# Column sums of the second ternary weight: three GpSimd additions and four products of ones in place of sixteen products

### What does this kernel compute?

```python
def ternarize_weights(w):
    gamma = jnp.mean(jnp.abs(w))
    return jnp.sign(jnp.round(w / (gamma + EPS))) * gamma

def bitlinear(x, w):
    xn = layer_norm(x)
    x_hat = xn + stop_gradient(absmax_quant(xn) - xn)
    w_hat = w + stop_gradient(ternarize_weights(w) - w)
    return jnp.einsum('bsd,od->bso', x_hat, w_hat)
...
h = bitlinear(x, w_fc)          # 512 -> 2048
h = gelu(h, approximate=False)
h = bitlinear(h, w_proj)        # 2048 -> 512
...
x = x + 0.5 * ffn(layernorm(x))
x = x + attn(layernorm(x), W, b)
x = x + 0.5 * ffn(layernorm(x))
```

### What does the change do?

Each of the four parts of `wp` is 128 partitions x 4 blocks x 512 elements. GpSimd adds parts 0 and 1, then part 2, then part 3, into a fp16 tile `tsum16` of the same shape, which lies in the first half of `Gacc`. TensorE sums the four blocks of `tsum16` with products of ones after the last step of tile 0, instead of the sixteen of `wp` ahead of the first product of step 15.

```diff
+        tsum16 = Gacc[:, 0:2, :].rearrange("p c d -> p (c d)").bitcast(F16).rearrange("p (c d) -> p c d", d=D)
...
             pool.wait_ge(tern_p, 4)
+            for j in range(1, 4):
+                if j > 1:
+                    pool.wait_ge(tsum_added, j - 1)
+                tt(tsum16, tsum16 if j > 1 else wp[:, 0:4, :], wp[:, 4 * j:4 * j + 4, :], ALU.add, saturate=False
+                   ).then_inc(tsum_added, 1)
             nc.gpsimd.memset(hlA[:, 0, :, D:D + 2], 1.0).then_inc(one_set, 1)
...
                 if b == 6:
                     pe.wait_ge(scal, 6)
-                if b == 15:
-                    pe.wait_ge(tern_p, 4)
-                    for c in range(FB):
-                        last = nc.tensor.matmul(HG[:], ones16[:], wp[:, c, :], start=(c == 0),
-                                                stop=(c == FB - 1))
-                    last.then_inc(tsum_ready, 1)
 
             tile(0, False, False, first)
+            pe.wait_ge(tsum_added, 3)
+            for c in range(4):
+                last = nc.tensor.matmul(HG[:], ones16[:], tsum16[:, c, :], start=(c == 0), stop=(c == 3))
+            last.then_inc(tsum_ready, 1)
```

More of the change, by code:

```diff
@@ L242, in macaron_kernel @@
         tsum_ready, tsum_saved = sem("tsum_ready"), sem("tsum_saved")
+        tsum_added = sem("tsum_added")
         u_chain, u_scale, u_hi, u_lo = (sem(n) for n in ("u_chain", "u_scale", "u_hi", "u_lo"))
```

### Where does the old version spend its time?

How to read it: one execution, slowest core, us unless ns; L and a number is a source line. 1 busy time by engine, 2 the same in 40 slices (tenths; PEclk the granted TensorE clock), 3 DMA queues, 4 the chain that set the end, 5 groups by cost and what they waited for, 6 DMA issues and landing times.

```text
span 1046.6 us, 16829 instructions
## 1 busy us (share of the span) xinstructions
PE 1021.1 (98%) x5178; PEld 483.5 (46%) x5178; DVE 791.9 (76%) x1423; ACT 745.5 (71%) x1633; POOL 432.5 (41%) x1118
## 2 busy tenths in 40 slices
PE   3999999999999999999999999999999999999998
PEld 1444544445454455544544544454444444444443
DVE  7989787887868678888688785788766767766645
ACT  6876787786868656687587685565877767766875
POOL 1537556463627336444173133254422334333310
PEclk9999999999999999999999999999999999999999
DMA  9675868588657757666557587576566767755764
GB/s 361 121 135 114 177 121 166 94 157 164 132 111 140 143 98 150 105 113 117 95 110 123 92 159 113 122 164 129 114 137 124 142 130 131 148 104 111 139 128 111
DMA packets 436777, 139.80 MB, mean 134 GB/s; under 512 B 425936, under 2 KB 425936, under 8 KB 436176
## 3 DMA queue, kind: packets, MB, share of 16 engines
q1 hardware_dynamic: 430560, 123.00, 61.0%
q0 software_dynamic: 4576, 15.73, 6.0%
q10 hardware_dynamic: 1552, 0.01, 0.1%
HBM read 25.17 MB, written 8.39 MB: 32 GB/s over the span
## 4 chain that ended last, share of the span: by engine, by line
PE 81%; DVE 6%; DMA 4%; POOL 3%; issue 3%; ACT 1%; SPq 1%; DVEq 0%; POOLq 0%; ACTq 0%
PE A L647 35%; PE H L596 17%; PE HY L596 8%; PE S L691 7%; PE HG L596 4%; PE S L665 3%; PE H L588 2%; DMA Gacc<-WT 2%; DMA X<-wfT 1%; PE SQ L665 1%; PE SQ L762 1%; DVE scratch L1305 1%; DVE scratch L1144 1%; DVE X L1152 1%; ACT xT L976 1%
## 5 line engine op out<-in xcount | busy, mean ns | idle before, releaser
L647 PE MATMUL A<-wp,scratch 128*128 128x512 fp8e4 x1984 | 468.1, 379 | 0.8 <-DVE X L1152 0.5
L647 PEld LDWEIGHTS A<-wp,scratch 128*128 128x128 f16 x1984 | 193.6, 98 | 236.2 <-issue 2.2
L1144 DVE SCALAR_TENSOR_TENSOR scratch<-scratch,kap 128x512 f16<-128x512 f32 x256 | 191.1, 747 | 102.7 <-ACT scratch L896 101.5
L596 PE MATMUL H<-wf,xT 128*128 128x512 fp8e4 x960 | 227.3, 379 | 2.2 <-DMA xT<-scratch 1.0
L896 ACT ACTIVATE scratch<-scratch,kap 128x512 f16<-128x512 f32 x256 | 184.8, 722 | 8.3
L903 ACT ACTIVATE scratch<-scratch 128x512 fp8e4<-128x512 f32 x256 | 157.5, 615 | 0.0
L596 PEld LDWEIGHTS H<-wf,xT 128*128 128x128 f16 x960 | 92.7, 98 | 111.8 <-DVE HG L1132 3.3
L596 PE MATMUL HY<-wf,xT 128*128 128x512 fp8e4 x480 | 123.2, 379 | 0.0
L479 POOL TENSOR_TENSOR g_half<-g_tot 128x8 f32<-128x8 f32 x31 | 9.1, 295 | 271.3 <-ACT scratch L903 271.3
L888 ACT ACTIVATE scratch<-scratch,hscale 128x512 f32<-128x512 f32 x60 | 43.3, 721 | 107.5 <-DVE scratch L1138 107.4
L888 ACT ACTIVATE scratch<-HY,hscale 128x512 f32<-128x512 f32 x60 | 41.0, 683 | 79.2 <-PE HY L596 79.2
(11 more groups left out here) (270 smaller groups left out, 1486.1 us busy)
## 6 DMA issues: line engine op xcount, KB each, us to landing
out<-X SPq DMA_DIRECT2D x32, 256.0 KB, 2.5
X<-x POOLq DMA_DIRECT2D x14, 512.0 KB, 5.0
X<-wfT SPq DMA_DIRECT2D x4, 1024.0 KB, 9.7
scratch<-scratch SPq DMA_TRANSPOSE x256, 3.2
qT<-WT POOLq DMA_DIRECT2D x12, 256.0 KB, 3.9
Gacc<-WT POOLq DMA_DIRECT2D x12, 256.0 KB, 3.9
X<-wpT SPq DMA_DIRECT2D x2, 1024.0 KB, 15.8
scratch<-wpT SPq DMA_DIRECT2D x2, 1024.0 KB, 20.1
```

What stands on the lines that cost most here:

```text
L596: last = nc.tensor.matmul(dst[:], xT_block(G // 2, rows, h, c), wf[:, G % 2, block, c, :], start=start and c == 0 and h == 0, stop=False, ...
L647: last = nc.tensor.matmul(A_of(u)[:], GT[:, Q % T_RING, 4 * h + f, :], wp[:, 4 * j + f, :], start=(first and f == 0 and h == 0), stop=(las ...
L1144: V.scalar_tensor_tensor(g[:, D:2 * D], gf[:, Q % G_RING, :], kap[:, 0:1], g[:, 0:D], ALU.mult, ALU.subtract).then_inc(lo_done, 1)
```

### How long did it take before?

| what | before |
|---|---|
| median of 3 runs | 1047.08 us |
| the profiled execution: time, span of the trace | 1048.39 us, 1046.6 us |
| PE (TensorE matmul) busy | 1021.1 us, 98% |
| DVE (VectorE) busy | 791.9 us, 76% |
| ACT (ScalarE) busy | 745.5 us, 71% |
| POOL (GpSimd) busy | 432.5 us, 41% |
| chain that ended last, share of PE | 81% |
| granted TensorE clock | 1.0 of full speed |

### Did it help?

The edit cost 0.93% of the run time.

The kernel became slower: 1057.85 us against 1048.37 us, medians of 6 runs each on the same chip, ratio 1.0093 with a 95% interval of 1.0072 to 1.0115. The prediction was 1058 us.

What follows compares the result with a forecast made beforehand. The prediction named TensorE as setting the end, with VectorE full until its seed at 83.57 us. It added 11 us of VectorE delay to 1047 us, the 2.6 us saving vanishing in TensorE's wait: 1058 us, range 1049 to 1062.

Steps and rivals of the forecast that it cites:

- The price of the additions: GpSimd, from about 65.0 us: 4.1 us per addition of 2048 elements, between 2.7 and 5.5 us; 12.3 us for three.
- The hold: VectorE, from 65 us to its seed at 83.57 us: the additions delay its operations, moving the seed by nearly 12 us.
- a guess from the other direction: End of tile 0: long GpSimd additions hold VectorE up in turn, one VectorE operation getting in between two of them.
- The rule: Two-input work on GpSimd and VectorE excludes each other, read from a tiny GpSimd operation at 55.89 us taking 2.10 us.
- The move of the end: Seed at 83.57 us moves by nearly 12 us, TensorE has no later slack: 11 us added to 1047 us.
- One step: End of tile 0: TensorE runs without a gap and sets the end, so twelve fewer products take 2.6 us off it.
- the case that the additions do not hold VectorE: Additions run at the cast's rate, end by 73 us, most of the saving stays: 1045 us; any faster result had chance 0.10.

### Why was the prediction right, and where a step of it was off?

The main cause: the long GpSimd additions shut VectorE's two-input operations out, for 10.7 us in all, at a place where VectorE has no idle time and TensorE waits for what it makes: the seed, a sum that VectorE writes into TensorE's bank `HG`. With the additions alone, TensorE's old products back and no wait for a sum anywhere, the kernel took 1059.66 us against 1048.12 us (ratio 1.0114, 1.0099 to 1.0129). With the products alone and no addition it took 1047.76 us (0.9994, 0.9983 to 1.0006). So the additions alone make the whole loss, and taking the new wait of TensorE away gives nothing back.

The price of the additions was taken as 4.1 us each, 12.3 us for three, between the rate of a cast and twice that. They took 4.19 us for the first and 8.93 us for the other two, 13.1 us: a little more than taken. The Trainium skill, GPSIMD Engine Reference, section 3.1, gives 4497 ns for an addition of 2048 float32 elements per partition; these, on fp8 and fp16, come close to it (4.16 to 4.69 us).

The hold was shorter than the additions: 3.57, 3.64 and 3.50 us, 10.7 us of the 13.1 us. The prediction set the two nearly equal, so a price on the low side and a hold taken as the whole of it partly made up for each other.

That the additions hold VectorE up in turn, with one VectorE operation getting in between two of them, was a guess from the other direction: before the change a tiny GpSimd operation had been held for 2.10 us by a VectorE operation. It proved right. Three VectorE operations that take 0.75, 1.21 and 1.23 us elsewhere in the same trace took 4.32, 4.85 and 4.73 us. The rule was put as two-input work on both engines excluding each other, and that was too narrow on one side: one-input copies on GpSimd, 2.47 us each, stretched the same three operations to 2.38, 2.90 and 2.79 us and the kernel to 1052.7 us. The Trainium skill, SBUF — State Buffer, section "Who interferes with whom", states the wider rule: a VectorE instruction with two SBUF inputs contends with a GpSimd instruction that reads SBUF; the lock on the port pair that the two share is exclusive, and the order of issue decides who blocks. These rows agree: copies with one input lengthened VectorE's two-input operations too.

The move of the end was taken as nearly the whole hold, 11 us, because VectorE is full until that seed and TensorE has no slack behind it. The hold was 10.7 us, the seed came 10.70 us late (94.27 against 83.57 us), TensorE's product behind it 10.69 us late, of which 0.56 us came back at the next seed, and the medians differ by 9.5 us. That the forecast of 1058 us lies 0.15 us from the median of 1057.85 us is in part luck: it added 11 us, 1.5 us more than measured, to 1047 us for the kernel before, which took 1048.37 us in the runs measured beside the change. With one addition in place of three the seed was 3.53 us late and the kernel 3.1 us slower (1051.19 against 1048.12 us): the loss follows the number of additions, without any wait for sums.

One step failed, though the forecast did not hang on it. The prediction began by calling TensorE the engine that sets the end here, counted 2.6 us as saved, and gave 1045 us for the case that the additions do not hold VectorE; only its sum let the 2.6 us vanish. The saving is worth almost nothing: with the four products and no addition TensorE idles 0.52 us for transposed activations and 1.89 us at the seed, the time is that of before within the noise, and the trace keeps 0.6 us. TensorE is busy 98% of the whole span, but at the end of tile 0 VectorE sets when it goes on, so the best case of the change lay near no change, not at 1045 us. The wait at 84.31 us in the profile before, behind the seed that ends at 84.25 us, was the sign of it: the prediction had TensorE run without a gap there, but it idled 0.2 us for the seed.

TensorE's waiting is also dearer than its length. Late in its wait of 6.16 us the granted clock fell, and it was at the full level again from 88 us, after TensorE had gone on at 84.17 us, as the windows of the changed kernel show (TensorE's granted clock is the number ahead of the last two):

```profile
60.00:72.00 12.00, 12.00 (x57) 5.36 (x55) 10.84 (x7) 10.74 (x27) 6.79 (x2) 1.00 0.72 148
72.00:78.00 6.00, 0.23 (x2) 0.00 (x0) 5.96 (x2) 0.68 (x3) 5.92 (x2) 0.97 0.22 15
78.00:82.00 4.00, 1.89 (x4) 0.44 (x4) 4.00 (x5) 0.00 (x0) 3.75 (x7) 0.50 0.13 26
82.00:88.00 6.00, 3.83 (x10) 1.39 (x11) 5.93 (x8) 0.22 (x1) 5.33 (x9) 0.51 0.72 135
88.00:92.00 4.00, 4.00 (x20) 1.79 (x19) 3.90 (x8) 2.06 (x4) 3.46 (x8) 1.00 0.35 66
```

At 0.50, the lower level of 1.2 GHz, four products took 1.86 us where four took 1.03 us before this stretch and after it. In the changed kernel this cost nothing beyond what the late seed cost, since TensorE still waited 0.22 us for the seed; with one addition in place of three TensorE came to its product 0.55 us after the seed's end.

### What carries over to other kernels?

Before work is moved to an engine that looks idle, look at whose operations its own will shut out: a long elementwise operation on GpSimd costs VectorE most of its length where VectorE has two-input work queued (3.6 of 4.2 us for one addition, 4.9 of 7.4 us for three copies), and the profile here books that as VectorE's busy time, not as a wait. Before matmuls are taken out, follow the next wait of TensorE behind them: if another engine ends it, the time saved mostly lengthens that wait, however high TensorE's share of the span is (here 2.4 of 2.6 us). When a loss has two candidate causes in one stretch, run each half of the change alone.

### What did the runs show of the hardware that was not expected?

The hand-over is regular: with both queues full, one VectorE operation ran behind each long GpSimd operation, in all four traces with them (the changed kernel, the additions alone, one addition, three copies), so the number of held operations can be counted ahead. The hold on each is less than the GpSimd operation's own time: 3.50 to 3.64 us beside additions of 4.16 to 4.69 us, 1.56 to 1.69 us beside copies of 2.24 to 2.77 us. That the rest is GpSimd's own waiting for VectorE's operation in between fits the order of the starts, but no run shows it by itself.

A one-input reduction of VectorE was not held. In the profile before, GpSimd's four casts of 10.60 to 13.33 us lie beside it, and it took what a reduction of the same shape takes later with no GpSimd work beside it (VectorE's timeline):

```profile
11.74 2.27 DVE L1516 TENSOR_REDUCE absum<-X 128x1 f32<-128x2048 f32 x1
...
23.98 2.29 DVE L1550 TENSOR_REDUCE absum<-scratch 128x1 f32<-128x2048 f32 x1
```
